# Depthwise stage of a four-block image kernel: row pairs shifted by one row, nine band matrices a channel in place of eleven

### What is the reference?

```python
y = einsum('bhwc,cd->bhwd', x, Wf) + bf          # query, ctx and 4 gates
ctx, gates = y[..., C:2*C], y[..., 2*C:]
ctx_all = 0
for l, k in enumerate((k0, k1, k2)):             # depthwise 3x3, 5x5, 7x7, one after the other
    ctx = gelu(dwconv_same(ctx, k))
    ctx_all = ctx_all + ctx * gates[..., l:l + 1]
ctx_global = gelu(mean(ctx, axis=(1, 2)))
ctx_all = ctx_all + ctx_global * gates[..., 3:]
modulator = einsum('bhwc,cd->bhwd', ctx_all, Wh) + bh
x_out = q * modulator                            # then layer norm and a projection
```

### Which lines change?

Level 0 reads row pairs that start one row earlier, and level 2 writes pairs that start one row earlier, so that a 3x3 level needs 2 offsets and the 7x7 level 4: 2 + 3 + 4 band matrices. Level 2 then has 29 pairs, kept in 30 columns an image (`RQ`), where level 0 and 1 keep 28. The sum of levels 0 and 1 is moved by one row with two DMAs from `acc` to `moved`, then added to level 2 in `total`; the inputs are loaded in two shifted pieces; the late gates are shifted once at the start of the stage. The mean uses two more matmuls for the half pairs at the ends. The last stage undoes the shift as it reads `gated_d`, with four loads a tile in place of one.

```diff
-OFFS = tuple((r + 1) // 2 for r in RADII)
-NMAT = tuple(2 * o + 1 for o in OFFS)
+RQ = RP + 2
+SHIFT = (-1, 0, 1)
+NMAT = (2, 3, 4)
...
-    gated_d = nc.dram_tensor("gated_d", (C, RPW, B, RP), F32).ap()
+    gated_d = nc.dram_tensor("gated_d", (C, RPW, B, RQ), F32).ap()
...
+                def shifted(dst, src, landed):
+
+                    n = dst.shape[1]
+                    sp.dma_start(dst[0:HW, 1:n], src[HW:RPW, 0:n - 1]).then_inc(landed, 16)
+                    sp.dma_start(dst[HW:RPW, :], src[0:HW, :]).then_inc(landed, 16)
...
                 def load_input(k, b):
-                    sp.dma_start(src0[b][:], ctx_d[bass.ds(k, 1)].rearrange("c p b j -> p (c b) j"))\
-                      .then_inc(src_in[b], 16)
+                    shifted(src0[b][:].rearrange("p b j -> p (b j)"),
+                            ctx_d[bass.ds(k, 1)].rearrange("c p b j -> p (c b j)"), src_in[b])
+
+                def move(k, b):
+                    sp.wait_ge(early_sum, k + 1)
+                    shifted(moved[b][:].rearrange("p b j -> p (b j)"), acc[b][:].rearrange("p b j -> p (b j)"), moved_in[b])
...
                     load_input(k + 2, b)
                     load_mats(k + 2, b, 1)
+                    move(k, b)
                     sp.wait_ge(dw_done[2], NB * (k + 1))
...
+                sp.wait_ge(pads_clear, 1)
                 for k in (0, 1):
...
                 def mean(k, b):
                     pe.wait_ge(colsum_ready, k + 1)
-                    pe.matmul(bank[6][0:RPW, 0:B], pos_mean[:], colsum[b][:], start=True, stop=True).then_inc(mean_done, 1)
+                    pe.matmul(bank[6][0:RPW, 0:B], pos_mean[:], colsum[b][:], start=True, stop=False)
+                    pe.matmul(bank[6][0:RPW, 0:B], top_mean[:], gel[NL - 1][b][:, :, 0], start=False, stop=False)
+                    pe.matmul(bank[6][0:RPW, 0:B], end_mean[:], gel[NL - 1][b][:, :, RP], start=False, stop=True)\
+                      .then_inc(mean_done, 1)
...
-                    v.wait_ge(gated_stored[b], 16 * i + 16)
-                    v.tensor_tensor(acc[b][:], gel[0][b][:], gates[:, :, 0, :], ALU.mult).then_inc(first_gated, 1)
...
+                    k = 2 * i + b
+                    v.wait_ge(moved_in[b], 32 * i + 32)
+                    v.tensor_tensor(acc[b][:, :, 0:RP], gel[0][b][:], gates[:, 0, :, 0:RP], ALU.mult).then_inc(first_gated, 1)
+                    v.wait_ge(first_gated, k + 1 + 2)
+                    v.wait_ge(part_ready[0], k + 1 + 2)
+                    v.tensor_tensor(acc[b][:, :, 0:RP], acc[b][:, :, 0:RP], part[0][b][:], ALU.add).then_inc(early_sum, 1)
+
+                def sum_up(i, b):
+
+                    k = 2 * i + b
                     v.wait_ge(gated_stored[b], 16 * i + 16)
...
+                    v.wait_ge(moved_in[b], 32 * i + 64)
+                    v.wait_ge(part_ready[1], k + 1 + 2)
+                    v.tensor_tensor(total[b][:], part[1][b][:], moved[b][:], ALU.add).then_inc(sum_step, 1)
+                    v.wait_ge(sum_step, k + 1)
+                    v.wait_ge(part_ready[2], k + 1 + 2)
+                    v.tensor_tensor(total[b][:], total[b][:], part[2][b][:], ALU.add).then_inc(gated_ready, 1)
...
-                    v.tensor_reduce(colsum[b][:], gel[2][b][:], AX.X, ALU.add).then_inc(colsum_ready, 1)
+                    v.tensor_reduce(colsum[b][:], gel[2][b][:, :, 1:RP], AX.X, ALU.add).then_inc(colsum_ready, 1)
...
                 def load_gated(t):
-                    sp.dma_start(g_in[:].rearrange("p c b j -> p c (b j)"),
-                                 gated_d[:, :, bass.ds(2 * t, 2), :].rearrange("c p b j -> p c (b j)"))\
-                      .then_inc(g_loaded, 16)
+                    for b in (0, 1):
+                        own = gated_d[:, :, bass.ds(2 * t + b, 1), :].rearrange("c p b j -> p (c b) j")
+                        sp.dma_start(g_in[0:HW, :, b, :], own[HW:RPW, :, 0:RP]).then_inc(g_loaded, 16)
+                        sp.dma_start(g_in[HW:RPW, :, b, :], own[0:HW, :, 1:RP + 1]).then_inc(g_loaded, 16)
```

More of the change, by code:

```diff
@@ L35 @@
 NL = len(RADII)
-OFFS = tuple((r + 1) // 2 for r in RADII)
-NMAT = tuple(2 * o + 1 for o in OFFS)
+RQ = RP + 2
+SHIFT = (-1, 0, 1)
+NMAT = (2, 3, 4)
 MAT0 = tuple(sum(NMAT[:l]) for l in range(NL))
 MATS = sum(NMAT)
-PADJ = max(OFFS)
-JP = RP + 2 * PADJ
+PADJ = 2
+JP = RQ + 2 * PADJ
 ZROWS = tuple(2 * r + 5 for r in RADII)
@@ L80, in build @@
         pos_mean = sb("pos_mean", [RPW, RPW])
+        top_mean = sb("top_mean", [RPW, RPW])
+        end_mean = sb("end_mean", [RPW, RPW])
         eps_ln = sb("eps_ln", [128, 1])
@@ L110, in build @@
         code_norm = sb("code_norm", [128, NCODE], BF16)
-        gates = sb("gates", [RPW, B, NG, RP])
+        gates = sb("gates", [RPW, NG, B, RQ])
         norm3 = sb("norm3", [128, T, 2])
@@ L230, in _ @@
                 link(pool.memset(pos_mean[:], 1.0 / NPOS))
+                link(pool.memset(top_mean[:], 1.0 / NPOS))
+                keep_band(top_mean[:], [[0, RPW]], 1, HW, RPW - 1)
+                link(pool.memset(end_mean[:], 1.0 / NPOS))
+                keep_band(end_mean[:], [[0, RPW]], 1, 0, HW - 1)
                 link(pool.memset(ident[:], 1.0))
@@ L895, in context @@
                                     ctx_bias[:].unsqueeze(1).unsqueeze(1).broadcast_to([RPW, n, 2, C]), ALU.add)
-                    v.tensor_tensor(gates[:, bass.ds(2 * t, 2), :, FG * g:FG * g + n].rearrange("p b l j -> p j b l"),
+                    v.tensor_tensor(gates[:, :, bass.ds(2 * t, 2), FG * g:FG * g + n].rearrange("p l b j -> p j b l"),
                                     src[:, :, 128:136].rearrange("p j (b l) -> p j b l", b=2),
@@ L959, in _ @@
                 v.memset(ctx_t[:], 0.0)
+                v.memset(gates[:], 0.0)
                 v.memset(x_hi[:].bitcast(F32), 0.0)
@@ L1000, in build @@
             lev_lo = [[sb(f"lev_lo{l}_{i}", [RPW, B, JP], F32R, ctx=ph) for i in (0, 1)] for l in range(NL)]
-            gel = [[sb(f"gel{l}_{i}", [RPW, B, RP], ctx=ph) for i in (0, 1)] for l in range(NL)]
-            acc = [sb(f"acc{i}", [RPW, B, RP], ctx=ph) for i in (0, 1)]
-            part = [[sb(f"part{l}_{i}", [RPW, B, RP], ctx=ph) for i in (0, 1)] for l in range(1, NG)]
+            gel = [[sb(f"gel{l}_{i}", [RPW, B, RP if l < NL - 1 else RQ], ctx=ph) for i in (0, 1)] for l in range(NL)]
+            acc = [sb(f"acc{i}", [RPW, B, RQ], ctx=ph) for i in (0, 1)]
+            moved = [sb(f"moved{i}", [RPW, B, RQ], ctx=ph) for i in (0, 1)]
+            total = [sb(f"total3_{i}", [RPW, B, RQ], ctx=ph) for i in (0, 1)]
+            part = [[sb(f"part{l}_{i}", [RPW, B, RP if l < NL - 1 else RQ], ctx=ph) for i in (0, 1)] for l in range(1, NG)]
+            late_gates = sb("late_gates", [RPW, 2, B, RQ], ctx=ph)
             colsum = [sb(f"colsum{i}", [RPW, B], ctx=ph) for i in (0, 1)]
@@ L1021, in build @@
             sum_step = sem("sum_step")
+            early_sum = sem("early_sum")
+            moved_in = [sem(f"moved_in{i}") for i in (0, 1)]
+            late_gates_in = sem("late_gates_in")
             gated_ready = sem("gated_ready")
@@ L1038, in _ @@
                     sp.sem_inc(gated_stored[b], 16)
+                    sp.sem_inc(moved_in[b], 32)
+                def shifted(dst, src, landed):
+                    n = dst.shape[1]
+                    sp.dma_start(dst[0:HW, 1:n], src[HW:RPW, 0:n - 1]).then_inc(landed, 16)
+                    sp.dma_start(dst[HW:RPW, :], src[0:HW, :]).then_inc(landed, 16)
                 def load_mats(k, b, l):
                     for par in (0, 1):
-                        row = ZROW0[l] + RADII[l] + 2 - 2 * OFFS[l] - par
+                        row = ZROW0[l] + RADII[l] - SHIFT[l] - par
                         src = bands_d[bass.ds(k, 1), :, :, row:row + 2 * NMAT[l], :]
@@ L1065, in store @@
                     sp.wait_ge(gated_ready, k + 1 + 2)
-                    sp.dma_start(gated_d[bass.ds(k, 1)].rearrange("c p b j -> p (c b) j"), acc[b][:])\
+                    sp.dma_start(gated_d[bass.ds(k, 1)].rearrange("c p b j -> p (c b) j"), total[b][:])\
                       .then_inc(gated_stored[b], 16)
+                sp.wait_ge(pads_clear, 1)
                 for k in (0, 1):
@@ L1071, in _ @@
                     load_input(k, k)
+                    if k == 0:
+                        shifted(late_gates[:].rearrange("p l b j -> p (l b j)"),
+                                gates[:, 2:NG, :, :].rearrange("p l b j -> p (l b j)"), late_gates_in)
                     load_mats(k, k, 1)
@@ L1081, in _ @@
                 for k in range(C - 4, C):
+                    if k >= C - 2:
+                        move(k, k % 2)
                     store(k, k % 2)
@@ L1095, in level @@
                             pe.wait_ge(lo_ready[l - 1], NB * k + h + 1)
+                        n_out = gel[l][b].shape[2]
                         for o in range(NMAT[l]):
-                            j = PADJ + OFFS[l] - o
```

(41 more changed lines are left out.)

### What does the profiler show before the change?

How to read it: one execution, slowest core, us unless ns; L and a number is a source line. 1 busy time by engine, 2 the same in 40 slices (tenths; PEclk the granted TensorE clock), 3 DMA queues, 4 the chain that set the end, 5 groups by cost and what they waited for, 6 DMA issues and landing times. The chain is left out here.

```text
span 4953.4 us, 90217 instructions
## 1 busy us (share of the span) xinstructions
PE 4278.7 (86%) x29191; PEld 3089.1 (62%) x29191; DVE 3877.7 (78%) x7342; ACT 2355.5 (48%) x4771; POOL 2782.1 (56%) x1745
## 2 busy tenths in 40 slices
PE   3668889898998888899799999996999999888882
PEld 2557777777777777777677777774444444444330
DVE  4648877777777787786488888884899989988893
ACT  1434444444444444443244444443676766666661
POOL 2424444444444444443266666662688888888887
PEclk9989999999999999999899999998999999999996
DMA  7951111110111111111344444443243443433522
GB/s 135 181 103 42 42 42 42 42 39 19 41 29 42 42 42 42 42 29 29 100 134 127 129 133 134 128 127 85 48 90 58 83 72 58 96 59 58 96 32 43
DMA packets 622748, 361.58 MB, mean 73 GB/s; under 512 B 554416, under 2 KB 583088, under 8 KB 615984
## 3 DMA queue, kind: packets, MB, share of 16 engines
q1 hardware_dynamic: 509424, 330.36, 26.2%
q0 software_dynamic: 112896, 25.74, 6.0%
HBM read 247.89 MB, written 151.46 MB: 81 GB/s over the span
## 5 line engine op out<-in xcount | busy, mean ns | idle before, releaser
L1672 POOL DMA_INDIRECT y_out<-code_rows_d,code x768 | 1186.5, 1545 | 338.3 <-issue 210.8
L1100 PE MATMUL psum<-lev_hi,mats 112*112 112x448 f32 x2816 | 871.2, 392 | 25.3 <-POOL lev_lo L1180 24.9
L528 POOL TENSOR_TENSOR prob<-prob,top 98x784 f32<-98x784 f32 x256 | 384.7, 1503 | 697.6 <-DVE top L822 697.6
L1100 PEld LDWEIGHTS psum<-lev_hi,mats 112*112 112x112 f32 x2816 | 496.6, 178 | 152.7 <-issue 25.9
L536 POOL TENSOR_TENSOR prob<-prob,inv 98x784 f32<-98x784 f32 x256 | 381.7, 1512 | 350.4 <-DVE inv L843 350.4
L591 ACT ACTIVATE prob_t<-psum 98x392 f32<-98x392 f32 x512 | 227.4, 494 | 688.9 <-PE psum L675 688.9
L1762 DVE MAX8 best<-psum 128x8 f32<-128x512 f32 x784 | 502.0, 682 | 60.1 <-PE psum L1476 46.2
L1100 PE MATMUL psum<-lev_lo,mats 112*112 112x448 f32 x1408 | 549.0, 390 | 0.0
L1766 DVE FIND_INDEX8 code<-best,psum 128x8 uint32<-128x512 f32 x784 | 532.4, 692 | 0.0
L653 PE MATMUL psum<-k_heads,q_diag 128*98 128x196 f32 x2048 | 400.7, 340 | 149.2 <-DVE prob L816 61.0
L1473 PE MATMUL psum<-codes,x_s 64*128 64x512 f32 x1536 | 454.8, 669 | 57.4 <-DVE code L1766 29.7
(11 more groups left out here) (192 smaller groups left out, 9119.6 us busy)
## 6 DMA issues: line engine op xcount, KB each, us to landing
bands_d<-taps_d SPq DMA_DIRECT2D x56, 756.0 KB, 10.9
mats<-bands_d SPq DMA_DIRECT2D x256, 147.0 KB
mats<-bands_d SPq DMA_DIRECT2D x128, 245.0 KB
ctx_d<-ctx_t SPq DMA_DIRECT2D x16, 1792.0 KB, 11.1
src<-ctx_d SPq DMA_DIRECT2D x64, 448.0 KB, 3.9
x_in<-in_x SPq DMA_DIRECT2D x16, 1568.0 KB, 7.4
resid_d<-x SPq DMA_DIRECT2D x16, 1568.0 KB, 5.7
gated_d<-acc SPq DMA_DIRECT2D x64, 392.0 KB, 4.0
```

The source lines that it names most:

```text
L528: pool.tensor_tensor(rows[h], rows[h], top[b][:, cols[h]].unsqueeze(2).broadcast_to([2 * TOK, HSC, TOK]), ALU.subtract).then_inc(less_top, 1)
L1100: ins = pe.matmul(bank[NB * l + h][0:RPW, 0:IH * RP], mats[l][b][:, part, o, :], x, start=(o == 0 and n == 0), stop=(o == NMAT[l] - 1 and ...
L1672: pool.indirect_dma_start(out=y_out[:, o, m, j, :], out_offset=None, in_=code_rows_d[:, :], in_offset=bass.IndirectOffsetOnAxis(ap=code[:, ...
```

### How fast was the old version?

| | us |
|---|---|
| median of 3 runs | 4955.4 (4954.76 to 4962.02) |
| profiled execution, its own time | 4955.19 |
| its span in the trace | 4953.4 |
| PE / DVE / ACT / POOL busy over the span | 4278.7 / 3877.7 / 2355.5 / 2782.1 |
| depthwise stores, first and last issued | 2456.3 and 3393.0 |
| last stage's loads of the gated sums, first and last issued | 3396.7 and 4679.9 |

### What happened to the run time?

The kernel now needs 0.82% more time.

The changed kernel takes 4996.32 us (median of 4 runs, 4994.27 to 5002.76) against 4955.08 us before (4 runs): the ratio is 1.0082, with a 95% interval from 1.0065 to 1.0100. It is about 41 us slower.

A forecast was written before the change was run, and what follows sets the result against it. The prediction took TensorE and VectorE, both near 13.4 us a channel, to bound the depthwise stage, with a channel at 13.8 us. It summed 4955 - 77 + 10 + 12 + 10 = 4910 us, 8 times in 10 between 4850 and 4970.

The forecast's parts named there:

- That TensorE would need much less: Depthwise stage: with 54 band matmuls a channel in place of 66, TensorE wants about 13.4 us, from 15.0.
- That a channel would take 13.8 us: Depthwise stage: TensorE and VectorE both near 13.4 us, a channel put at 13.8, saving 77 us over 64 channels.
- That the danger lay in what the change adds beside the matmuls: Costs paid once or a tile: +10 us at the depthwise stage's start, +12 and +10 us in the last stage.
- The move of the early sum by DMA: Depthwise stage: the move has a whole channel's time to land and should be hidden.
- My way to a slower kernel: Cut loads take 36 us, gathers run dry 7 us in 15 tiles, channel 14.3 us: near 5037 us; slower 0.15.
- a side case: Within the slower way: VectorE and GpSimd in each other's way hold a channel at 14.3 us, saving only 45 us.
- Start of the stage: Depthwise stage: first loads wait for the clearing of the pads, about +10 us.
- Last stage: Loads of gated sums in rows half as long land in some 26 us, from 17.9; +12 and +10 us.
- the exposed first loads of the gated sums: Last stage: the first loads, cut into shorter rows, are not hidden, about +12 us.
- gathers running dry: Last stage: 10 us added for tiles where GpSimd's work in hand runs out while later loads stop TensorE.
- the reserve: Last stage: GpSimd sets the pace with 49 gathers of 1.545 us a tile and has work in hand.

### Why was the prediction wrong?

The forecast was 4910 us, faster; measured were 4996 us, 41 us slower. The main cause: VectorE's sums stand still while GpSimd runs products over SBUF, the on-chip memory from which both read, and with fewer matmuls mostly two such products fall on a channel's sums where one did before. So the channels of the depthwise stage saved nothing: they cost 15 us in place of saving 77, and the start of the stage (24.6 us) and the last stage (8.1 us) came on top.

**That TensorE would need much less: right, and undersold.** I put TensorE's need at 13.4 us a channel, from 15.0. With GpSimd's two colliding products replaced mostly by fills with zeros, TensorE was busy without a gap and a channel took 12.79 us; the kernel then took 4846.5 us, 108 us less than before.

**That a channel would take 13.8 us: the step that failed.** I added up VectorE's instructions by their mean durations in the trace before, 13.3 us in all, as if a duration belonged to the instruction. It did not. A sum of 30 columns an image takes 1.16 us by itself; one that begins while GpSimd runs a product over SBUF stands still until that product ends and then takes its 1.02 us: 3.47 and 3.09 us for the two late sums of one channel. The mean of 1.78 us before was already a mixture: of three sums two took 1.09 us and one, held by GpSimd's work on the next input, over 3.1 us. With fewer matmuls level 2 ends sooner, and GpSimd's gate product follows that input work after 0.4 us in the mean instead of 1.2 us; both now meet the sums, and the two late ones averaged 2.1 and 3.0 us. VectorE was busy for 186 of 200 us, which is 14.3 us a channel in place of 13.3, and a channel took 15.30 us.

That this is the main cause is shown by two runs. With GpSimd's two products cut to 2 of 32 images, the two sums fell to 1.22 and 1.17 us and the kernel to 4844.9 us. With fills put in the place of what was cut, so that GpSimd was busy for as much of the time as in the changed kernel (136.5 and 135.5 of 200 us) and took nearly as long for its two results (2.7 and 2.3 us, against 3.0 each) but mostly read nothing for them, the sums stayed at 1.21 and 1.16 us, VectorE was busy for 10.7 us a channel, and the kernel took 4846.5 us. So it is neither GpSimd's load nor its lateness but its reading beside VectorE's sums, and taking it away is worth 150 us. In these 150 us lies what TensorE's granted clock gives back, 1.00 in the run with the fills and 0.92 to 0.96 in the changed kernel; that part was not separated. The Trainium skill, page "SBUF — State Buffer", sections "Who interferes with whom" and "Summary: rules for kernel authors", says that a VectorE instruction with two SBUF inputs contends with a GpSimd instruction that reads SBUF, not with one that only writes it, and that the second to issue is blocked until the first is through. The traces agree: 3.09 us beside a product, 1.16 us beside fills, and the column sum, which has one input, took 1.04 us in the changed kernel and in both of these runs.

Even in the run with the fills VectorE is not free. Its four low parts a channel have two inputs each, and half of them are still held by GpSimd's two other products: they take 1.38 us in the mean there and 0.61 us at best. No run moved those products, so what they cost is not shown.

**That the danger lay in what the change adds beside the matmuls: only in part.** With the same number of matmuls taken from the kernel before, and nothing else of the change, a channel still took 14.78 us and the kernel 4933.5 us. The saving of matmuls alone was thus worth 20 us, where I had put 77 on the stage. The move of the early sum by DMA is not what holds a channel: apart from one wait of 4.1 us in the last channel no late sum waited for it, and it was there in the runs at 12.79 us. My way to a slower kernel went mostly through the last stage's loads, 105 us in 15 tiles, and none of that came. The range of 4850 to 4970 us failed for the same reason as the 4910: I had seen VectorE and GpSimd in each other's way only as a side case, at 14.3 us a channel.

**Start of the stage: right in kind, +24.6 us in place of +10.** Fifteen fills, one after the other, now stand ahead of the first load, which had waited for none: it was issued at 2429.5 us instead of 2405.3 (7 us of that were already there when the first fill began, a loss that I had put at nothing). With the inputs' buffers cleared first, and the other waits and the loads of the late gates moved back, the first matmul came 20.6 us earlier and the kernel took 4975.2 us, 21.1 us less.

**Last stage: a loss as forecast, but smaller and by another way.** I had given it 12 us for the exposed first loads of the gated sums and 10 us for gathers running dry; it lost 8.1 us. GpSimd's first gather began 107.2 us into the stage instead of 98.8, and after that it never waited more than 0.32 us, so the reserve was enough and the 10 us were nothing. That this miss of 14 us and the start's of 15 cancel is luck. The loss at the start comes by the load of the stream `x_in`, through which the profile's chain of work that ended last runs in both kernels. It now stands behind four issues:

```profile
3435.59 0.36 SPq L1417 DMA_DIRECT2D g_in<-gated_d  x1
3435.99 2.62 SPq L1418 DMA_DIRECT2D g_in<-gated_d  x1
3438.66 3.53 SPq L1417 DMA_DIRECT2D g_in<-gated_d  x1
3442.23 3.51 SPq L1418 DMA_DIRECT2D g_in<-gated_d  x1
3445.78 3.41 SPq L1412 DMA_DIRECT2D x_in<-resid_d  x1
```

In this timeline of the sync engine after the change (start, duration), the load of `x_in` is issued 10.2 us after the first one and lands 20.3 us after it; before, it followed after 0.4 us and landed after 13.7.

### What carries over to other kernels?

Before a second engine's mean durations are added up as its need, look at the spread of each: two instructions of one shape at 1.09 and 3.1 us mean that something holds them, and the time held depends on what else runs then. When the leading engine is made faster, ask which instructions of VectorE with two inputs in SBUF will then stand beside products of GpSimd that read SBUF; here the cheaper schedule moved them onto each other. Clear only what the first loads need before they are issued.

### What did the runs show of the hardware?

VectorE's time held by GpSimd is counted as busy, not as a wait: 188.74 of 200 us were "busy" in a stage whose channel fell by 2.5 us when little but GpSimd's reading for two of its products was taken away. How long the issue of a DMA holds the sync engine depends on more than the DMA itself: of the four loads at the start of the last stage, all in runs of 112 bytes (28 values a channel and image), the first took 0.36 us and the others 2.6 to 3.5 us; before, the single load with runs twice as long took 0.35 us, and the `x_in` load right behind it 6.76 us. What the length of the runs adds was not separated. And TensorE's granted clock fell from 1.00 to between 0.92 and 0.96 in stretches where it stood idle for a tenth of the time; it was 1.00 in the run in which it had no gaps.
